# Second layer's self-attention: values, reciprocals and scalings by pairs of tiles instead of by halves

### What does this kernel compute?

```python
def _L1_attn_ref(X):
    raw_weights = jnp.einsum('bnd,bmd->bnm', X, X)
    weights = jax.nn.softmax(raw_weights, axis=-1)
    y = jnp.einsum('bnm,bmd->bnd', weights, X).astype(jnp.float32)
    return y
...
h = h + _L1_attn_ref(_layernorm(h, axis=-1))
h = h + _L1_ffn_ref(_layernorm(h, axis=-1), L1_ffn_Wg, L1_ffn_W1, L1_ffn_b1, L1_ffn_W2, L1_ffn_b2)
```

### Which lines change?

TensorE forms values pair by pair (one bank each), in the order: pair 0, scores of the second half, pairs 1, 2, 3; the two fillers between the second half's scores and values are dropped. VectorE takes one reciprocal for each pair, four instead of two, and works through tiles 0 to 3 pair by pair: reciprocal, scalings, statistics, with the reciprocal of pair 2 ahead of the statistics of pair 1. ScalarE waits for the reciprocal of each pair instead of for both halves'.

```diff
@@ -559,8 +559,8 @@
                 act.wait_ge(S["self_full"], c + 1)
                 act.activation(s_prob[:, tiles].rearrange("p t j -> p (t j)"), bank[c][:, 0:TH * L], ACT.Exp,
                                bias=self_shift[:, 0:1]).then_inc(S["self_probs"], 1)
-            act.wait_ge(S["self_recip"], 2)
             for t in range(TH, NT):
+                act.wait_ge(S["self_recip"], t // 2 + 1)
                 act.activation(y_s[:, t - TH], self_in_bank(t)[:, 0:XG], ACT.Copy, scale=s_recip[:, t:t + 1])\
                     .then_inc(S["self_scaled"], 1)
 
@@ -883,11 +883,11 @@
                         last = mm(bank[c][b2 * L:(b2 + 1) * L, o:o + L], x4f[:, img], x4f[:, img], start=True, stop=True)
                 last.then_inc(S["self_full"], 1)
 
-            def self_values(c):
-
-                pe.wait_ge(S["self_probs"], c + 1)
-                pe.wait_ge(S["h2_ready"], c + 1)
-                for t in range(c * TH, (c + 1) * TH):
+            def self_values(pair):
+
+                pe.wait_ge(S["self_probs"], pair // 2 + 1)
+                pe.wait_ge(S["h2_ready"], pair // 2 + 1)
+                for t in range(2 * pair, 2 * pair + 2):
                     for b2 in range(2):
                         rows = slice(b2 * L, (b2 + 1) * L)
                         last = mm(self_in_bank(t)[rows], s_prob[rows, t], xn_g[rows, t], start=True, stop=True)
@@ -901,8 +901,9 @@
             pe.wait_ge(S["one_column"], 1)
             self_values(0)
             self_scores(1)
-            keep_busy(2, 6)
             self_values(1)
+            self_values(2)
+            self_values(3)
             keep_busy(20, 6)
             pe.wait_ge(S["choice"], 3)
             pe.transpose(bank[3][0:NT * E1, 0:P], choice[:, 2].rearrange("p t e -> p (t e)"), ident)\
@@ -1258,25 +1259,27 @@
 
             link(dve.memset(st[0:NT * E1, 1], 1.0))
 
-            def self_recip(c):
-
-                dve.wait_ge(S["self_y"], c + 1)
-                z = banks[:, 2 + 2 * c:4 + 2 * c, 0:2 * XZ].rearrange("p b (t x) -> p b t x", t=2)[:, :, :, XG:XZ]
-                dve.reciprocal(s_recip[:, c * TH:(c + 1) * TH].rearrange("p (b t x) -> p b t x", b=2, x=1), z)\
-                    .then_inc(S["self_recip"], 1)
+            def self_recip(pair):
+
+                dve.wait_ge(S["self_y"], pair + 1)
+                z = bank[2 + pair][:, 0:2 * XZ].rearrange("p (t x) -> p t x", t=2)[:, :, XG:XZ]
+                dve.reciprocal(s_recip[:, 2 * pair:2 * pair + 2].unsqueeze(2), z).then_inc(S["self_recip"], 1)
 
             def h3_tile(t):
                 return h_g[:, t, 0:X]
 
-            self_recip(0)
-            dve.wait_ge(S["self_recip"], 1)
-            for t in range(TH):
-                dve.scalar_tensor_tensor(out=h_g[:, t], in0=self_in_bank(t)[:, 0:XG], scalar=s_recip[:, t:t + 1], in1=h_g[:, t],
-                                         op0=ALU.mult, op1=ALU.add).then_inc(S["h3_tile"], 1)
-            self_recip(1)
-            for t in range(TH):
-                dve.wait_ge(S["h3_tile"], t + 1)
-                norm_stats(3, h_g[:, :, 0:X], t)
+            for pair in range(2):
+                self_recip(pair)
+                dve.wait_ge(S["self_recip"], pair + 1)
+                for t in range(2 * pair, 2 * pair + 2):
+                    dve.scalar_tensor_tensor(out=h_g[:, t], in0=self_in_bank(t)[:, 0:XG], scalar=s_recip[:, t:t + 1],
+                                             in1=h_g[:, t], op0=ALU.mult, op1=ALU.add).then_inc(S["h3_tile"], 1)
+                if pair:
+                    self_recip(2)
+                for t in range(2 * pair, 2 * pair + 2):
+                    dve.wait_ge(S["h3_tile"], t + 1)
+                    norm_stats(3, h_g[:, :, 0:X], t)
+            self_recip(3)
             norm_moments(3, 0)
             for t in range(TH, NT, 2):
                 dve.wait_ge(S["self_scaled"], t - TH + 2)
```

### Where does the old version spend its time?

How to read it: one execution, slowest core, us unless ns; L and a number is a source line. 1 busy time by engine, 2 the same in 40 slices (tenths; PEclk the granted TensorE clock), 3 DMA queues, 4 the chain that set the end, 5 groups by cost and what they waited for, 6 DMA issues and landing times.

```text
span 222.1 us, 4280 instructions
## 1 busy us (share of the span) xinstructions
PE 201.3 (91%) x1499; PEld 155.3 (70%) x1505; DVE 157.1 (71%) x363; ACT 132.0 (59%) x233; POOL 78.4 (35%) x76
## 2 busy tenths in 40 slices
PE   7797999998647999999999999999999897689993
PEld 3256686866646888788888888888888562379973
DVE  4377573587898679978777777777786849984323
ACT  5157657887646589676767676767664233454520
POOL 0005981025246010854444444443433303470000
PEclk9999999999999999999999999999999999999999
DMA  5999505866780000061413141511110000000003
GB/s 174 315 358 263 245 0 122 174 134 128 160 215 24 3 0 0 10 189 56 135 46 146 51 138 43 146 44 53 38 58 0 0 3 1 0 3 0 0 0 94
DMA packets 28065, 19.83 MB, mean 89 GB/s; under 512 B 23696, under 2 KB 25040, under 8 KB 27920
## 3 DMA queue, kind: packets, MB, share of 16 engines
q1 hardware_dynamic: 28048, 19.61, 31.7%
HBM read 15.90 MB, written 3.70 MB: 88 GB/s over the span
## 4 chain that ended last, share of the span: by engine, by line
PE 72%; DVE 14%; DMA 5%; ACT 3%; issue 2%; POOL 2%; SPq 1%; DVEq 0%; ACTq 0%
PE banks L609 18%; PE banks L610 17%; PE banks L611 17%; PE banks L950 3%; PE banks L719 3%; DMA x_in<-x_cols 3%; PE banks L633 3%; DMA rel_sb<-rel_dram 2%; PE banks L972 2%; PE banks L770 2%; PE banks L617 2%; DVE xn L1071 1%; DVE onehot L1328 1%; DVE stats L1057 1%; PE banks L623 1%
## 5 line engine op out<-in xcount | busy, mean ns | idle before, releaser
L510 ACT ACTIVATE banks<-banks,b 128x512 f32<-128x512 f32 x64 | 40.3, 662 | 16.4 <-PE banks L611 13.9
L1173 DVE TENSOR_TENSOR hid_lo<-banks,hid_hi 128x512 fp32r<-128x512 f32 x64 | 40.9, 681 | 0.0
L1182 DVE CAST hid_hi<-banks 128x512 fp32r<-128x512 f32 x32 | 21.9, 686 | 14.3 <-ACT banks L510 14.3
L325 POOL TENSOR_TENSOR w_lo<-raw,w_hi 128x1024 fp32r<-128x1024 f32 x8 | 19.2, 2400 | 24.8 <-ACT w_hi L521 23.9
L343 POOL TENSOR_TENSOR acc<-acc,scaled 128x512 f32<-128x512 f32 x15 | 19.5, 1297 | 18.4 <-DVE scaled L1222 18.2
L609 PE MATMUL banks<-xt_hi,w_hi 128*128 128x512 f32 x64 | 25.8, 403 | 0.0
L611 PE MATMUL banks<-xt_hi,w_lo 128*128 128x512 f32 x64 | 25.4, 397 | 0.0
L610 PE MATMUL banks<-xt_lo,w_hi 128*128 128x512 f32 x64 | 25.4, 397 | 0.0
L610 PE MATMUL banks<-hid_lo,w_hi 128*128 128x512 f32 x64 | 25.2, 394 | 0.0
L609 PE MATMUL banks<-hid_hi,w_hi 128*128 128x512 f32 x64 | 25.1, 393 | 0.0
L611 PE MATMUL banks<-hid_hi,w_lo 128*128 128x512 f32 x64 | 24.9, 389 | 0.0
(11 more groups left out here) (201 smaller groups left out, 417.6 us busy)
## 6 DMA issues: line engine op xcount, KB each, us to landing
raw<-moe SPq DMA_DIRECT2D x8, 512.0 KB, 5.2
comb_bc<-comb_dram SPq DMA_DIRECT2D x8, 512.0 KB, 4.2
m<-moe SPq DMA_DIRECT2D x1, 2060.0 KB, 8.7
rel_dram<-pos_sb SPq DMA_DIRECT2D x8, 256.0 KB, 3.4
rel_sb<-rel_dram SPq DMA_DIRECT2D x16, 128.0 KB, 3.7
x_in<-x_cols SPq DMA_DIRECT2D x2, 512.0 KB, 6.6
rel_dram<-pads SPq DMA_DIRECT2D x4, 256.0 KB, 6.8
qw<-qkv_w SPq DMA_DIRECT2D x1, 768.0 KB, 9.0
```

The source lines that it names most:

```text
L325: pool.tensor_tensor(w_lo[j][:], raw[j][:], w_hi[j][:].bitcast(F32), ALU.subtract)\
L510: act.activation(bank[ft][:], bank[ft][:], ACT.Silu, bias=b1[j][:, ft:ft + 1]).then_inc(S["silu"], 1)
L1173: dve.tensor_tensor(hid_lo[:, c, ft], bank[ft][:], hid_hi[:, c, ft].bitcast(F32), ALU.subtract)\
L1182: dve.tensor_copy(hid_hi[:, c, 2 * pair + 1], bank[2 * pair + 1][:]).then_inc(S["h_hi"], 1)
```

### How long did it take before?

| what | before |
|---|---|
| time, median of 3 runs | 223.07 us |
| the profiled execution's own time | 224.9 us |
| its span | 222.1 us |
| PE busy | 201.3 us (91%) |
| DVE busy | 157.1 us (71%) |
| ACT busy | 132.0 us (59%) |
| POOL busy | 78.4 us (35%) |

### Did it help?

New time over old: 0.9951, so close to no change.

The kernel takes 222.28 us after the change (median of 20 runs) against 223.37 us for the kernel before on the same chips (20 runs): a ratio of 0.9951, 95% interval 0.9937 to 0.9965. That is 1.09 us less.

The account below looks back on a forecast made before the run. One chain of short steps across engines bounds the kernel up to the second power, and VectorE decides; 0.58 + 1.38 - 0.4 - 0.5, about 1.05 us, less a little for hand-offs, gives 222.1 us, range 221.7 to 222.5.

Parts of the forecast that it names:

- All behind the second power moves with it: After GpSimd's second power run: choice, top-k, one-hots and gather hang on it, so the chain's gain should arrive whole.
- The second half's scores come about 0.45 us earlier, its last values 0.4 us, as the second pair takes the place of the fillers: TensorE: with one pair in front, second half's scores come about 0.45 us earlier; values end near 182.4 instead of 182.8.
- The first reciprocal comes 0.58 us earlier: VectorE: its first reciprocal comes about 0.58 us earlier, with one pair's values in front instead of the first half's.
- VectorE gets 1.38 us of idle time back: VectorE: by pairs works through most of 1.38 us idle: 0.91 for second half's values, 0.17 and 0.30 for scaled tiles.
- Two more reciprocals cost 0.4 us: VectorE: two more reciprocals at 0.18 us with their waits cost some 0.4 us against the gain.
- About 0.5 us of waits stay, for the second pair's values and for results just written: VectorE: about 0.5 us of waits stay, for the second pair's values and for its own results just written.
- ScalarE starts its scalings about 0.76 us earlier (near 182.3 instead of 183.06 us), and the first two are done before VectorE asks: ScalarE: four scalings, now 1.17 us from 183.06, can begin near 182.3 us; first two done before VectorE asks.
- The clock: TensorE without the two fillers: a gap lowers granted clock, later matmuls pay more, ending near 224.0 us; unlikely, slower 0.03.

### Why the prediction came out, and which of its terms did not

The forecast was 222.1 us, in a range of 221.7 to 222.5; 222.28 us was measured. As a gain, the forecast was 0.97 us from 223.07 us, the median of 3 runs; measured were 1.09 us from 223.37 us. The main cause of the gain is that VectorE and ScalarE go by pairs: before, VectorE worked on whole halves and stood idle for 0.91 us until the last of the second half's values; by pairs it starts 0.47 us earlier and fills that time with work that it has to do anyway. With the pairs on VectorE and ScalarE alone, in TensorE's old order and with the two fillers, the stage from the first half's scores to the second power took 7.47 us, against 8.23 us before and 7.13 us with the whole change: 0.76 of 1.10 us. TensorE's new order without the fillers, with the other engines still on halves, gave 0.20 us in the stage and no gain in the time (ratio 1.0027, interval 0.9996 to 1.0058). The two together give 0.14 us more than their sum: by halves, VectorE gets its first reciprocal later when the scores stand between the pairs.

The chain of waits of the kernel before, around VectorE's two additions of the scaled tiles:

```profile
184.08 0.17 issue
184.25 0.06 DVE h_g L1283
184.31 0.30 issue
184.61 0.43 DVE h_g L1283
```

Point by point:

- **All behind the second power moves with it.** Right. From that power to the end there are 35.9 us before and after, and the 1.10 us of the stage stand in the time as 1.09 us.
- **The second half's scores come about 0.45 us earlier, its last values 0.4 us, as the second pair takes the place of the fillers.** Right. Counted from the first half's scores, the second half's scores start at 1.96 instead of 2.40 us and its last values end at 4.38 instead of 4.81 us. The place of the fillers is needed for it: with the two fillers put back into the kernel after, the stage took 7.54 us instead of 7.13 us.
- **The first reciprocal comes 0.58 us earlier.** Too large. It comes 2.10 us after the first half's scores instead of 2.57 us, 0.47 us earlier. I took half of the values' 1.16 us, but 8 matmuls take 0.69 us from first start to last end and 16 take 1.16 us, which is 0.059 us for each further one and about 0.22 us that both groups pay once; halving the group does not halve it.
- **VectorE gets 1.38 us of idle time back.** The forecast counted on 0.91 us ahead of the second half's reciprocal and on 0.17 and 0.30 us as waits for the tiles that ScalarE scales. This step failed in part. The 0.91 us ahead of the second half's reciprocal are gone, and so are 0.13 of the 0.17 us ahead of the first addition. The 0.30 us were no wait: they stand as "issue" between two additions in the chain of waits, but the first addition runs for 0.44 us from 184.25 us, past the start of the second at 184.61 us. ScalarE's first two scaled tiles were also ready by then (its fourth scaling starts at 183.84 us, and VectorE's moments end at 184.08 us), so the 0.17 us were not a wait for them either. The idle time given back is 1.04 us.
- **Two more reciprocals cost 0.4 us.** Too large: 0.14 us. On the chain, two reciprocals took 0.22 and 0.18 us before; four take 0.21, 0.18, 0.08 and 0.07 us after. The first two are read by the next instruction, which waits for their end; the last two stand in front of statistics and moments that don't read them, and overlap with their neighbours. (The second one before was not read by the next instruction either, but VectorE came to it from idle time, so there was nothing to overlap with ahead of it.) The Trainium skill, "VectorE: DVE Perf Modes", section "The DRAIN you can't avoid", says that a next VectorE instruction which is not held, that is, need not wait for the earlier ones to finish, starts before the pipeline has emptied; the trace agrees: the statistics start at 181.48 us, while the reciprocal in front of them runs from 181.40 us for 0.16 us.
- **About 0.5 us of waits stay, for the second pair's values and for results just written.** Too large, and of another kind: 0.27 us. VectorE does not wait for the second pair's values: there is no idle time ahead of its reciprocal at 180.65 us. The scalings of tiles 0 to 3 take 0.09 us more in two groups than in one, the statistics and moments 0.01 us more, and the two additions 0.17 us more, as the second one now waits for ScalarE's last scaling (182.76 us).
- **ScalarE starts its scalings about 0.76 us earlier (near 182.3 instead of 183.06 us), and the first two are done before VectorE asks.** Right. They start 0.83 us earlier in the stage. With ScalarE made to wait for all four reciprocals, and nothing else changed, the stage takes 0.45 us longer and VectorE idles 0.47 us ahead of its additions.
- **The clock.** The way to a slower kernel was a lower granted clock without the fillers. In the trace after, it stays at 1.00 from the stage to the end of TensorE's last matmul (216.84 us).

So the sum was 0.58 + 1.38 - 0.4 - 0.5 = 1.06 us, and in its place stands 0.47 + 1.04 - 0.14 - 0.27 = 1.10 us. The mechanism held: VectorE and ScalarE by pairs carry most of the gain. That the sum came so close is luck in part: the gains were set 0.45 us too high and the costs 0.49 us too high, and these errors cancelled.

### What carries over to other kernels?

Where an engine works on halves and idles for the second half, split its work to the granularity at which the producer delivers (here a PSUM bank), and split every consumer with it: the producer's order alone, with the consumer still waiting for whole halves, gave next to nothing (0.20 of 1.10 us). Here a small extra instruction was cheap where it stood among other work and the next instruction did not read its result (0.07 to 0.08 us for a reciprocal), and cost about 0.2 us where the next one did, so put it ahead of independent work. An "issue" piece in a chain is not yet idle time: look whether the engine's own timeline shows an instruction running there, and, on TensorE, whether there are as many matmuls as weight loads.

### What did the runs show of the hardware that was not expected?

- Two fillers cost more than the busy time that the trace shows for them. Put back between the values of two pairs, they moved the next values by 0.51 us and the stage by 0.41 us, with 0.38 us of busy time on record and 0.16 us of "issue" ahead. In these traces some groups of fillers have one matmul less than weight loads, and they are shorter by 0.21 to 0.23 us: 0.38 instead of 0.59 us for two, 4.26 instead of 4.49 us for twenty, each with 0.16 us of "issue" ahead. So that "issue" is read here as a filler without a record, not as idle time.
- VectorE's additions and GpSimd's power, both of them with two SBUF operands, touch each other only a little. When the addition starts 0.06 us ahead of the power, the power takes 1.25 us instead of 1.01 us; when the power starts 0.09 us ahead, as before the change, 0.17 us without work stand ahead of the addition, of which some 0.04 us are the usual hand-off. That the power causes the rest is argued from the order of the starts, not shown. The Trainium skill, "SBUF — State Buffer", section "SBUF: two separate sides", says of the port pair that VectorE and GpSimd share that whichever instruction starts first has it for its whole length and blocks the other fully; here the measurement decides otherwise, as the addition ran its usual 0.44 us from 184.25 us, inside the power's 1.01 us from 184.16 us (spans on GpSimd are rough). In the kernel whose ScalarE waits for all four reciprocals the addition starts 0.39 us behind the power (183.92 and 183.53 us), and both keep their usual length. The profile of the kernel before, its timeline:

```profile
184.16 1.01 POOL L298 TENSOR_TENSOR rstd<-mv,mhalf 128x4 f32<-128x4 f32 x1 [7.49 <-DVE mv L1061]
184.25 0.44 DVE L1283 TENSOR_TENSOR h_g<-y_s,h_g 128x272 f32<-128x272 f32 x1 [0.17 <-issue]
```

The kernel after, its timeline:

```profile
182.33 0.44 DVE L1286 TENSOR_TENSOR h_g<-y_s,h_g 128x272 f32<-128x272 f32 x1
182.39 1.25 POOL L298 TENSOR_TENSOR rstd<-mv,mhalf 128x4 f32<-128x4 f32 x1 [6.37 <-DVE mv L1062]
```
